# The same kernel with its instructions woven in another order

### What does this kernel compute?

```python
h = _L0_tok_ref(x, kernel, bias)          # windowed norm, 9-tap convolution, tanh, relu
h = h + _L0_attn_ref(_layernorm(h), ...)  # K, Q and embeddings by a hidden layer of 512; softmax(Q K^T) embs
h = h + _L0_ffn_ref(_layernorm(h), ...)   # norm, 128x128 product, gelu(fc1 of 512), fc2, 128x128 product, gelu
h = h + _L1_attn_ref(_layernorm(h), ...)  # 8 heads of 16: softmax(Q K^T / 4) V, out projection
h = h + _L1_ffn_ref(_layernorm(h), ...)   # top 2 of 8 experts, each gelu(x W1[e]) W2[e], W1 128x256
```

### Which lines change?

The four lists are replaced; they hold the same steps. Lane 1 is further behind lane 0 in most of them: its queries and keys come after lane 0's softmax, its `b` products after the larger part of lane 0's scores. In the second half batch 2 (lane 0) goes first into stage `b`, where batch 3 did before. The generators, instructions, waits and buffers are untouched.

TensorE's list, from lane 0's first feed-forward product to its maxima:

```diff
-        a1.attend/1 a1.attend/2 a0.fc1_0 a0.fc1_1 a0.fc1_2 a0.fc1_3 a0.fc2 a0.fc2/1 a0.fc2/2 a0.fc2/3
-        a1.turn2 a1.attn a0.last a1.fc1_0 a1.fc1_1 a1.fc1_2 a1.fc1_3 a1.fc2 a1.fc2/1 a1.fc2/2 a1.fc2/3
-        b0.turn1 a1.last b0.qk0 b0.qk0/k b0.qk1 b0.qk1/k b0.qk2 b0.qk2/k b1.turn1 b0.qk3 b0.qk3/k b0.values
-        b1.qk0 b0.s0 b0.s0/1 b0.s1 b1.qk0/k b0.s1/1 b0.s2 b0.s2/1 b0.s3 b0.s3/1 b0.s4 b0.s4/1 b0.s5 b0.s5/1
-        b0.s6 b0.s6/1 b1.qk1 b1.qk1/k b0.s7 b0.s7/1 b0.s8 b0.s8/1 b1.qk2 b0.s9 b0.s9/1 b0.s10 b0.s10/1
-        b0.s11 b0.s11/1 b1.qk2/k b1.qk3 b1.qk3/k b0.maxT b1.values b0.st0 b1.s0 b1.s0/1 b1.s1 b1.s1/1
-        b0.st0/1 b1.s2 b1.s2/1 b0.st0/2 b1.s3 b0.st1 b0.st1/1 b0.st1/2 b1.s3/1 b0.st2 b1.s4 b1.s4/1 b0.st2/1
...
+        a1.keys/3 a1.emb a1.emb/1 a1.emb/2 a1.scores a0.turn2 a0.attn a1.probsT a0.fc1_0 a0.fc1_1 a1.attend
+        a1.attend/1 a1.attend/2 a0.fc1_2 a0.fc1_3 a0.fc2 a0.fc2/1 a0.fc2/2 a0.fc2/3 a0.last a1.turn2 a1.attn
+        a1.fc1_0 a1.fc1_1 a1.fc1_2 a1.fc1_3 a1.fc2 b0.turn1 a1.fc2/1 a1.fc2/2 a1.fc2/3 b0.qk0 b0.qk0/k
+        b0.qk1 a1.last b0.qk1/k b0.qk2 b0.qk2/k b0.qk3 b0.qk3/k b0.values b0.s0 b0.s0/1 b0.s1 b0.s1/1 b0.s2
+        b0.s2/1 b0.s3 b0.s3/1 b0.s4 b0.s4/1 b0.s5 b0.s5/1 b0.s6 b1.turn1 b0.s6/1 b0.s7 b0.s7/1 b0.s8 b0.s8/1
+        b1.qk0 b1.qk0/k b1.qk1 b1.qk1/k b0.s9 b0.s9/1 b1.qk2 b0.s10 b1.qk2/k b0.s10/1 b1.qk3 b0.s11 b0.s11/1
+        b1.qk3/k b0.maxT b1.values b0.st0 b1.s0 b1.s0/1 b1.s1 b1.s1/1 b0.st0/1 b1.s2 b0.st0/2 b0.st1
+        b0.st1/1 b1.s2/1 b0.st1/2 b1.s3 b0.st2 b1.s3/1 b0.st2/1 b0.st2/2 b0.st3 b1.s4 b1.s4/1 b0.st3/1 b1.s5
+        b0.st3/2 b0.st4 b0.st4/1 b1.s5/1 b1.s6 b0.st4/2 b1.s6/1 b1.s7 b0.av0 b0.av0/1 b1.s7/1 b1.s8 b1.s8/1
```

VectorE's list, the same stretch:

```diff
-        a1.probsT a1.recip a0.attn a1.attend a1.moments2 a1.scale2 a1.scale3 a1.attn a0.last a0.result
-        b0.norm1 b0.scale1 a1.last b0.turn1 a1.result b1.norm1 b0.qk0 b0.qk0/k b0.qk1 b1.scale1 b0.qk1/k
-        b0.qk2 b0.qk2/k b1.turn1 b0.qk3 b0.qk3/k b0.s0 b0.s0/1 b0.s1 b0.s1/1 b0.s2 b0.s2/1 b0.s3 b0.s3/1
-        b0.s4 b0.s4/1 b0.s5 b0.s5/1 b0.s6 b1.qk0 b1.qk0/k b1.qk1 b0.s6/1 b0.s7 b0.s7/1 b0.s8 b0.s8/1 b0.s9
-        b0.s9/1 b0.s10 b0.s10/1 b0.s11 b1.qk1/k b1.qk2 b0.s11/1 b1.qk2/k b0.maxT b1.qk3 b1.qk3/k b0.maxT/0
-        b0.maxT/1 b0.maxT/2 b1.s0 b1.s0/1 b1.s1 b1.s1/1 b0.maxT/3 b1.s2 b1.s2/1 b1.s3 b1.s3/1 b1.s4 b1.s4/1
...
+        a0.attn a1.probsT a1.recip a1.attend a1.moments2 a1.scale2 a1.scale3 a0.last a0.result a1.attn
+        b0.norm1 b0.scale1 b0.turn1 b0.qk0 b0.qk0/k a1.last b0.qk1 b0.qk1/k b0.qk2 b0.qk2/k a1.result b0.qk3
+        b0.qk3/k b0.s0 b1.norm1 b0.s0/1 b0.s1 b0.s1/1 b0.s2 b0.s2/1 b1.scale1 b0.s3 b0.s3/1 b0.s4 b0.s4/1
+        b0.s5 b0.s5/1 b0.s6 b0.s6/1 b0.s7 b1.turn1 b0.s7/1 b0.s8 b0.s8/1 b1.qk0 b1.qk0/k b1.qk1 b0.s9
+        b1.qk1/k b1.qk2 b0.s9/1 b0.s10 b0.s10/1 b0.s11 b0.s11/1 b0.maxT b1.qk2/k b1.qk3 b0.maxT/0 b1.qk3/k
+        b0.maxT/1 b1.s0 b1.s0/1 b0.maxT/2 b0.maxT/3 b1.s1 b1.s1/1 b1.s2 b1.s2/1 b1.s3 b1.s3/1 b1.s4 b1.s4/1
         b1.s5 b1.s5/1 b1.s6 b1.s6/1 b1.s7 b1.s7/1 b1.s8 b1.s8/1 b1.s9 b1.s9/1 b1.s10 b1.s10/1 b1.s11
         b1.s11/1 b1.maxT b1.maxT/0 b1.maxT/1 b1.maxT/2 b1.maxT/3 b0.ctx b0.proj b0.norm2 b0.scale2 a2.window
```

TensorE's list in the second half, from the scores of batches 2 and 3 on (`c1.e7`, the last expert of batch 1, stands with both):

```diff
-        b3.s3/1 b2.s9 b2.s9/1 b2.s10 b2.s10/1 b2.s11 b2.s11/1 c1.p6 c1.e6 c1.e6/1 b2.maxT b3.s4 c1.e6/2
-        c1.q6 b3.s4/1 b2.st0 b2.st0/1 c1.e7 b3.s5 b3.s5/1 c1.e7/1 b3.s6 b3.s6/1 b2.st0/2 b2.st1 b2.st1/1
-        b3.s7 b3.s7/1 b2.st1/2 b3.s8 b2.st2 b3.s8/1 b2.st2/1 b2.st2/2 b3.s9 b2.st3 b3.s9/1 b2.st3/1 b2.st3/2
-        b3.s10 b3.s10/1 b2.st4 b2.st4/1 b2.st4/2 b3.s11 c1.e7/2 b2.av0 b2.av0/1 b2.av0/2 b2.st5 b3.s11/1
...
+        b2.st2/1 b3.s8/1 b3.s9 b3.s9/1 b2.st2/2 b2.st3 b3.s10 b3.s10/1 b2.st3/1 b2.st3/2 b2.st4 b3.s11
+        b3.s11/1 b2.st4/1 b2.st4/2 b2.av0 b2.av0/1 b2.av0/2 b2.st5 b2.st5/1 b3.maxT b3.st0 c1.e7 b2.st5/2
+        b2.st6 b3.st0/1 b3.st0/2 b2.st6/1 c1.e7/1 b2.st6/2 b3.st1 b3.st1/1 b2.st7 b2.st7/1 b3.st1/2 b3.st2
+        b2.st7/2 b2.av1 b2.av1/1 b2.av1/2 b3.st2/1 b2.ctx b3.st2/2 b3.st3 b3.st3/1 b3.st3/2 b2.ctxT b3.st4
+        c1.e7/2 b3.st4/1 b3.st4/2 b2.proj b3.av0 b3.av0/1 b3.av0/2 b3.st5 b3.st5/1 b3.st5/2 b3.st6 c2.turn2
```

More of the change, by code:

```diff
@@ L91 @@
     "gpsimd": """
[L92 to L97, removed]
+        b1.presets a0.window a0.root a1.window a0.rstd1 a1.root a1.rstd1 s0.fc1 a0.bias b0.presets s0.qk/0
+        s0.qk/1 s0.w1/0 s0.w1/1 s0.w1/2 a0.rstd2 s0.w1/3 a1.bias a1.rstd2 b0.rstd1 b0.bias b0.qk0/k b0.qk1/k
+        b0.qk2/k b1.rstd1 b0.qk3/k b1.bias b1.qk0/k b1.qk1/k b1.qk2/k b1.qk3/k a2.window b0.rstd2 a2.root
+        a2.rstd1 a3.window a3.root b1.rstd2 a3.rstd1 a3.bias a2.bias a2.rstd2 a3.rstd2 b2.rstd1 b3.rstd1
+        b2.bias b2.qk0/k b2.qk1/k b2.qk2/k b2.qk3/k b3.bias b3.qk0/k b3.qk1/k b3.qk2/k b3.qk3/k b2.rstd2
+        b3.rstd2
     """.split(),
@@ L101 @@
         a0.hid0/e a0.hid1 a0.hid1/e a0.hid2 a0.hid2/e a0.hid3 a0.hid3/e a0.queries a0.queries/1 a0.queries/2
[L102 to L105, removed]
@@ L116 @@
[L116 to L120, removed]
@@ L121 @@
[L121 to L135, removed]
@@ L141 @@
[L141 to L150, removed]
+        a0.queries/3 a0.keys a0.keys/1 a0.keys/2 a0.keys/3 a0.emb a0.emb/1 a0.emb/2 a1.turn1 a0.scores
@@ new lines @@
+        a1.hid0 a1.hid0/e a1.hid1 a1.hid1/e a0.probsT s0.ob a1.hid2 a1.hid2/e a0.attend a0.attend/1 a1.hid3
+        a1.hid3/e a0.attend/2 a1.queries a1.queries/1 a1.queries/2 a1.queries/3 a1.keys a1.keys/1 a1.keys/2
+        a1.keys/3 a1.emb a1.emb/1 a1.emb/2 a1.scores a0.turn2 a0.attn a1.probsT a0.fc1_0 a0.fc1_1 a1.attend
+        a1.attend/1 a1.attend/2 a0.fc1_2 a0.fc1_3 a0.fc2 a0.fc2/1 a0.fc2/2 a0.fc2/3 a0.last a1.turn2 a1.attn
+        a1.fc1_0 a1.fc1_1 a1.fc1_2 a1.fc1_3 a1.fc2 b0.turn1 a1.fc2/1 a1.fc2/2 a1.fc2/3 b0.qk0 b0.qk0/k
@@ new lines @@
+        b0.st3/2 b0.st4 b0.st4/1 b1.s5/1 b1.s6 b0.st4/2 b1.s6/1 b1.s7 b0.av0 b0.av0/1 b1.s7/1 b1.s8 b1.s8/1
+        b0.av0/2 b1.s9 b0.st5 b1.s9/1 b0.st5/1 b1.s10 b0.st5/2 b1.s10/1 b0.st6 b1.s11 b1.s11/1 b0.st6/1
+        b0.st6/2 b0.st7 b1.maxT b0.st7/1 b0.st7/2 b1.st0 b1.st0/1 b0.av1 b0.av1/1 b0.av1/2 b1.st0/2 b0.ctx
+        b1.st1 b1.st1/1 b1.st1/2 b1.st2 b0.ctxT b1.st2/1 b1.st2/2 b1.st3 b0.proj b1.st3/1 b1.st3/2 b1.st4
+        b1.st4/1 b1.st4/2 b1.av0 b1.av0/1 b1.av0/2 b1.st5 a2.window b1.st5/1 b1.st5/2 a2.conv c0.turn2
@@ new lines @@
+        b1.st6 b1.st6/1 a2.conv/1 c0.router b1.st6/2 b1.st7 a2.conv/2 b1.st7/1 b1.st7/2 c0.first b1.av1
+        b1.av1/1 b1.av1/2 c0.combT b1.ctx c0.bias b1.ctxT c0.p0 a2.turn1 b1.proj c0.e0 c0.e0/1 c0.e0/2 c0.q0
+        a2.hid0 a2.hid0/e a2.hid1 a2.hid1/e a2.hid2 a2.hid2/e a2.hid3 a3.window a3.conv a3.conv/1 a2.hid3/e
+        a3.conv/2 a2.queries a2.queries/1 a2.queries/2 c0.p1 a2.queries/3 c0.e1 a2.keys a2.keys/1 a2.keys/2
+        a2.keys/3 a2.emb c0.e1/1 c0.e1/2 a3.turn1 a2.emb/1 a2.emb/2 a3.hid0 a3.hid0/e a3.hid1 a3.hid1/e
@@ new lines @@
+        a3.hid2 a2.scores a3.hid2/e a3.hid3 a3.hid3/e c0.q1 c0.p2 a3.queries a3.queries/1 a3.queries/2
+        a3.queries/3 a3.keys a3.keys/1 a2.probsT c0.e2 c0.e2/1 c0.e2/2 a2.attend c0.q2 c0.p3 c0.e3 c0.e3/1
+        c0.e3/2 c0.q3 a2.attend/1 a3.keys/2 a2.attend/2 a3.keys/3 c0.p4 a3.emb c0.e4 a3.emb/1 a3.emb/2
+        c0.e4/1 c0.e4/2 a3.scores c0.q4 c0.p5 c0.e5 c0.e5/1 c0.e5/2 c0.q5 c0.p6 a2.turn2 a3.probsT a2.attn
+        a3.attend a3.attend/1 a3.attend/2 a2.fc1_0 c0.e6 c0.e6/1 a2.fc1_1 a2.fc1_2 c0.e6/2 c0.q6 a2.fc1_3
@@ new lines @@
+        a2.fc2 a2.fc2/1 a2.fc2/2 c0.e7 a3.turn2 c0.e7/1 c0.e7/2 a2.fc2/3 a3.attn c1.turn2 a2.last c1.router
+        a3.fc1_0 a3.fc1_1 a3.fc1_2 a3.fc1_3 a3.fc2 a3.fc2/1 a3.fc2/2 a3.fc2/3 c1.first a3.last b2.turn1
+        c1.combT b2.qk0 b2.qk0/k b2.qk1 c1.bias c1.p0 c1.e0 c1.e0/1 b2.qk1/k b2.qk2 b2.qk2/k c1.e0/2
+        b3.turn1 c1.q0 b2.qk3 c1.p1 b2.qk3/k b3.qk0 c1.e1 b2.values b2.s0 b2.s0/1 c1.e1/1 b2.s1 c1.e1/2
+        b2.s1/1 b2.s2 b3.qk0/k b3.qk1 b2.s2/1 b2.s3 b2.s3/1 b2.s4 b3.qk1/k b2.s4/1 c1.q1 b2.s5 b3.qk2
@@ new lines @@
+        b3.qk2/k c1.p2 b2.s5/1 b2.s6 b2.s6/1 c1.e2 c1.e2/1 c1.e2/2 b2.s7 c1.q2 b3.qk3 b3.qk3/k b2.s7/1 b2.s8
+        b3.values c1.p3 b2.s8/1 c1.e3 c1.e3/1 b2.s9 c1.e3/2 c1.q3 b2.s9/1 b3.s0 b2.s10 b3.s0/1 b2.s10/1
+        c1.p4 c1.e4 b3.s1 b3.s1/1 b2.s11 b2.s11/1 c1.e4/1 c1.e4/2 b3.s2 c1.q4 b3.s2/1 b3.s3 c1.p5 c1.e5
+        b2.maxT c1.e5/1 c1.e5/2 c1.q5 b2.st0 b3.s3/1 b2.st0/1 b3.s4 b3.s4/1 c1.p6 c1.e6 c1.e6/1 b3.s5
+        c1.e6/2 b3.s5/1 c1.q6 b3.s6 b3.s6/1 b3.s7 b2.st0/2 b2.st1 b3.s7/1 b2.st1/1 b3.s8 b2.st1/2 b2.st2
@@ new lines @@
+        b3.st6/1 b3.st6/2 c2.router b3.st7 b3.st7/1 b3.st7/2 c2.first b3.av1 b3.av1/1 b3.av1/2 c2.combT
+        b3.ctx c2.bias c2.p0 b3.ctxT c2.e0 c2.e0/1 c2.e0/2 c2.q0 b3.proj c2.p1 c2.e1 c2.e1/1 c2.e1/2 c2.q1
+        c2.p2 c2.e2 c3.turn2 c2.e2/1 c2.e2/2 c3.router c2.q2 c2.p3 c2.e3 c2.e3/1 c3.first c2.e3/2 c2.q3
+        c3.combT c2.p4 c3.bias c2.e4 c3.p0 c3.e0 c3.e0/1 c3.e0/2 c3.q0 c2.e4/1 c2.e4/2 c3.p1 c3.e1 c3.e1/1
```

(27 more changed lines are left out.)

64 lines of the change are left out of this document (34 added, 30 removed).

### What does the profiler show before the change?

How to read it: one execution, slowest core, us unless ns; L and a number is a source line. 1 busy time by engine, 2 the same in 40 slices (tenths; PEclk the granted TensorE clock), 3 DMA queues, 4 the chain that set the end, 5 groups by cost and what they waited for, 6 DMA issues and landing times.

```text
span 338.6 us, 5274 instructions; the slowest of 8 cores (336.4 to 338.6 us)
## 1 busy us (share of the span) xinstructions
PE 303.2 (90%) x1930; PEld 247.1 (73%) x1930; DVE 201.0 (59%) x623; ACT 180.4 (53%) x370; POOL 70.3 (21%) x120
## 2 busy tenths in 40 slices
...
DMA packets 3473, 7.43 MB, mean 22 GB/s; under 512 B 444, under 2 KB 2552, under 8 KB 3192
## 3 DMA queue, kind: packets, MB, share of 16 engines
...
## 4 chain that ended last, share of the span: by engine, by line
PE 62%; DVE 21%; ACT 11%; issue 3%; POOL 1%; DMA 1%; SPq 0%; DVEq 0%; ACTq 0%
PE PC L1027 7%; DVE MX L1412 7%; PE P L765 6%; ACT ET L1181 5%; PE P L914 4%; PE P L696 4%; PE P L932 4%; PE P L725 4%; PE P L698 4%; PE P L697 4%; PE P L1027 3%; PE P L775 3%; PE P L803 2%; PE PC L696 2%; PE P L895 2%
## 5 line engine op out<-in xcount | busy, mean ns | idle before, releaser
L1412 DVE TENSOR_REDUCE MX<-P 124x1 f32<-124x367 f32 x96 | 44.8, 530 | 5.7 <-PE P L895 5.3
L1181 ACT ACTIVATE ET<-P 124x372 f32<-124x372 f32 (+1 forms) x96 | 40.2, 493 | 5.9 <-PE P L932 4.6
L1212 ACT ACTIVATE G<-PC,C 128x372 f32<-128x372 f32 x48 | 27.1, 571 | 28.8 <-PE PC L698 28.6
L1027 PE MATMUL PC<-W,G 128*124 128x128 f32 x288 | 38.6, 273 | 0.7 <-ACT G L1212 0.7
L1027 PEld LDWEIGHTS PC<-W,G 128*124 128x124 f32 x288 | 36.6, 186 | 1.6 <-ACT G L1212 1.3
L932 PE MATMUL P<-Q,KZ 128*124 128x372 f32 (+1 forms) x96 | 32.1, 389 | 3.0 <-ACT ET L1181 1.6
L895 PE MATMUL P<-KZ,Q 128*124 128x372 f32 x96 | 31.9, 377 | 1.1 <-DVE MX L1412 0.7
L603 POOL TENSOR_TENSOR smA<-smA,EXPO 124x3 f32<-124x3 f32 (+1 forms) x12 | 12.2, 1014 | 90.2 <-DVE smA L1320 58.3
L932 PEld LDWEIGHTS P<-Q,KZ 128*124 128x124 f32 (+1 forms) x96 | 16.4, 183 | 15.5 <-ACT ET L1181 8.0
L1502 DVE SCALAR_TENSOR_TENSOR HC<-PC,CB,HC 124x128 f32<-124x128 f32 x72 | 20.8, 344 | 11.0 <-PE PC L1027 10.6
L1155 ACT ACTIVATE QKL<-P,C 128x372 fp32r<-128x372 f32 x32 | 19.7, 662 | 13.5 <-PE P L698 13.5
...
## 6 DMA issues: line engine op xcount, KB each, us to landing
...
```

The costliest lines, as they stand in the source:

```text
L1027: mm = pe.matmul(tm((e + 1) % 2, k.PC)[:, c, :], chunk(k.G1[:, (2 * e + j) % 4, :], c), w("w2", 2 * e + j), start=(j == 0), stop=(j == 1))
L1181: s.activation(l.ET[0:rows, h % ET_HEADS, k, :], l.P[0:rows, st_bank(i), 0:NT], ACT.Exp, scale=FACTOR).then_inc(l.exp1.sem, 1)
L1212: s.activation(k.G1[:, t % 4, :], k.PC[:, bank, 0:NT], ACT.Gelu, bias=col("b1", t))\
L1412: v.tensor_reduce(l.MX[:, u // CH, u % CH:u % CH + 1], l.P[0:TP, (1 + u) % 3, 0:L], AX.X, ALU.max)\
```

### How fast was the old version?

| | us |
|---|---|
| median of 3 runs (lowest, highest) | 341.39 (340.81, 341.41) |
| the profiled execution, its time | 340.45 |
| the profiled execution, span of its slowest core (2) | 338.6 |
| spans of the 8 cores | 336.4 to 338.6 |
| busy: TensorE | 303.2 (90%) |
| busy: VectorE | 201.0 (59%) |
| busy: ScalarE | 180.4 (53%) |
| busy: GpSimd | 70.3 (21%) |

### Did it help?

Slower: a run takes 1.1% more time than it did.

The kernel became 1.1% slower: 344.83 us median (4 runs, 344.04 to 345.43) against 341.10 us of the kernel before on the same chip (4 runs, 340.74 to 341.41); ratio 1.0108, 95% interval 1.008 to 1.0137. That is 3.7 us, outside the range of the prediction and on the other side.

What follows compares the result with a forecast made beforehand. The prediction took TensorE to bound most of the kernel, with VectorE the limit in the attention stages after the first hand-over; 341.4 - 0.9 (first half) - 0.6 (second half) = 339.9 us, range 337.6 to 342.6.

Steps and rivals of the forecast that it cites:

- 0.9 us in the first half: First half: gain taken between two readings, the hand-over's (1.2 us less, 0.6 us more) and VectorE's dense run starting sooner.
- 0.6 us in the second: Second half, 256 to 290 us, 2.20 us idle: keeping batch 2's expert work back as filler may win 0.6 us.
- There the order can hardly matter.: TensorE's full stretches, 147 to 212 us (64.66 of 65.00 us busy) and the last: order hardly changes the time.
- Every instruction stays, so the sum of work on each engine is unchanged: All engines: instructions and waits stay, so work per engine is unchanged and only idle time can move.
- The hand-over of the first half, 1.2 us to be won: TensorE's 1.19 us wait before lane 0's third stage: transposing inside lane 1's feed-forward products hides the copies, about 1.2 us less.
- The 0.6 us for lane 1's chain: Lane 1, transposition to first feed-forward product: lane 0's last product (0.82 us) no longer fills it, estimated 0.6 us more.
- VectorE's dense run should begin some 0.9 us sooner with the same work in it, and its end sets the exponential stage: VectorE's dense run from 80.72 us: starts some 0.9 us sooner, same work; its end sets the exponential stage.
- strongest way to the other side: Attention of lanes 0 and 1: two stretches of 1.5 us lost would give 343 us; slower overall had chance 0.28.
- first 1.5 us: Lane 0's scores run with few lane 1 products between them, its normalisation in VectorE's full stretch: a 1.5 us stretch.
- second 1.5 us: Lane 1's exponentials come later with nothing beside them: the other 1.5 us stretch.
- The 0.6 us for expert work kept back as filler: Second half, 256 to 290 us: holding back second-batch expert work to fill 2.20 us idle may win 0.6 us.

### Why was the prediction wrong?

The prediction was 339.9 us, from 341.4 less 0.9 us in the first half and 0.6 us in the second. Measured were 344.83 us against 341.10 us, 3.7 us more. The lags below are TensorE's: how much later a core has done the same sum of its work than the kernel before, whatever its order; medians of the 8 cores, less those of the kernel before itself. By them the first half (to 147 us) lost 1.0 us and the second 2.6 us, 3.6 us in all.

**The step that failed: "There the order can hardly matter."** The prediction took TensorE's full stretches (64.66 of 65.00 us busy from 147 to 212 us) as safe and looked only at idle time that the order could win. But a full stretch is full because of its order. The main cause of the measured outcome lies at its end: from 209 to 221 us the new order adds 2.5 us of lag, the same in all eight cores, of the 3.7 us in the total. From 209 to 222 us TensorE was busy 11.11 of 13.00 us where it had been 12.86 (core 0). With batch 3 further behind batch 2, batch 2's feed-forward block ends sooner (its last product at 209.6 instead of 217.7 us, median core). Batch 1's experts and batch 2's attention then start together: their transpositions are 1.5 us apart, where those of the experts and of batch 3's attention were 5.0 us apart before. Both have to pass through ScalarE and VectorE, and TensorE has no third piece of work; it waits 1.04 us for the experts' weights and 0.85 us for the low half of batch 2's input. In the kernel before the same chain from transposition to first attention product took 3.1 us and TensorE hardly paused, as experts were already running, and batch 2's feed-forward products covered the start of the experts. With the new order only from the first convolution of batch 2 on (132 us), the kernel took 1.0097 of the time before (1.0064 to 1.0129), the same 2.5 us or more at the same place.

What of the 2.5 us is shown: with batch 1's ranking on VectorE left out, all 2.5 us stayed. With the exponential of batch 1's router on ScalarE replaced by a copy as well, and two table loads of 1.28 us gone with it, the lag there is 1.7 us, while the same omission in the old order wins nothing there. So 0.8 us are ScalarE's queue. The other 1.7 us go with the chain transposition, copies, low half, which nothing covers; letting batch 2 go first made the 2.5 us 3.1. That a third piece of work, or more distance between the two starts, is what is missing is read from the kernel before; no run put it there.

**"Every instruction stays, so the sum of work on each engine is unchanged": not so on ScalarE.** The steps are the same, but in these traces a table load stands at each change between the exponential and the gelu, and the new order changes between them more often: 16 loads of 1.28 us instead of 12 in every core, and 187.0 us busy instead of 180.4. All four come with the second half of the lists: with the new order in the first half alone there are 12 loads, in the second half alone 16.

**The hand-over of the first half, 1.2 us to be won: right in size, and the wait had another cause.** The wait of 1.19 us before batch 0's first attention product went away, and in the median core that product came at 78.5 instead of 80.4 us. The prediction laid the wait to copies that come after lane 1's last feed-forward product. Both copies were done at 80.49 us, before that product ended (80.68 us); only the low half came later, at 81.19 us, as VectorE's list had lane 1's sum first. (The prediction calls this stage the third; it is `b`, the second.)

**The 0.6 us for lane 1's chain, no longer filled by a product of lane 0: not there.** Lane 1's first feed-forward product came at 72.8 us in both kernels (median core); the wait before it grew (1.67 us in core 0 instead of 1.01), but the chain did not end later. In the prediction's own terms 1.2 less 0.6 is 0.6; it took 0.9.

**"VectorE's dense run should begin some 0.9 us sooner with the same work in it, and its end sets the exponential stage": wrong.** The scores did begin sooner, at 85.5 instead of 87.8 us. But VectorE no longer was dense: 18.43 of 20.00 us busy from 83 to 103 us in core 0, against 19.87 before. Lane 1's products now mostly come at the end, and batch 0's maxima, with the step that collects them, were finished at 103.7 instead of 102.4 us. The 2.3 us won had been lost, and 1.3 us more. The prediction had named this as its strongest way to the other side, with 343 us as its outcome, beyond its own range of 342.6; its first 1.5 us were about right for this point. Its second 1.5 us, lane 1's exponentials with nothing beside them, did not come: from 109 to 147 us the lag falls by 1.4 us.

**A cause that it did not have: TensorE's clock.** With TensorE doing single score products between maxima, every core fell to 1.2 GHz at 88 to 91 us for 6.8 to 10.2 us. With otherwise useless products among the scores no core fell there (two did at 103 us), and the lag gathered from 71 to 109 us was 0.6 instead of 1.1 us in the least disturbed cores. So the order itself costs at most 0.6 us there, this fall some 0.5 us. The remaining 1.4 us of the median core's 2.5 go with another fall, at 69 to 77 us, which five of the eight cores had, for 3.4 or 6.8 us; in single cores it goes up to 2.2 us, the longer fall of core 3 included. This is read from cores with and without it in one execution; no run isolated it. 1.3 us of lag come back by 147 us, so that the three cores without that fall are some 0.4 us ahead there of an undisturbed core of the kernel before: what the order won in the first half is small, and the clock took more. With the new order only up to the first convolution of batch 2, the kernel took 1.0064 (1.0039 to 1.009), and there the 1.3 us did not come back; why they need both halves is open.

**The 0.6 us for expert work kept back as filler: not won.** From 256 to 290 us core 3 has 3.7 us idle instead of 2.2 (core 2 of the kernel before). Over the work after the second hand-over the lag moves by -0.7, -0.1 and +0.8 us, nothing in the sum. Holding back the last expert activation put two table loads and it, 3.1 us of ScalarE, between batch 2's exponentials (263.49 to 267.45 us, core 0), and TensorE's listed waits from 245 to 290 us grew from 2.0 to 3.3 us. What the loads cost no run isolated.

Sum of the medians from 42 us on, less those of the kernel before: -0.1 + 2.5 - 0.1 - 1.3 + 0.1 + 2.5 - 0.7 - 0.1 + 0.8 = +3.6 us, beside 3.7 us measured on the slowest core. The nearness is in part luck: the slowest core is one with more half-speed time (core 3, clock 0.960, 343.6 us), and which core that is differs.
